# Releasing weight loads earlier, waiting for them by quarters, one pass for both up products, and a transpose copy moved ahead of two x tiles

## The chip, the cores and the metric

The kernel runs on all 8 cores of one Trainium2 chip. Each core works on its own 16 of the 128 channels, and no core waits for another. The metric is the device time of the slowest core in microseconds (us), taken as the median over runs.

## What is computed

The input x has shape (32, 128, 2048): batch, channel, position. With `K` a convolution kernel per channel, a sum over 64 decaying modes, the reference is

```
y    = (causal convolution of x with K) + x * D, masked to each batch entry's length
q, s = dynamic_quant(bf16(y) * inv)            # per token: scale = max|.|/127, round; once for gate, once for up
h    = clip(silu(q_g @ w_gate.T * s_g * s_wgate) * (q_u @ w_up.T * s_u * s_wup), -10, 10)
q, s = dynamic_quant(bf16(h) * inv_inter)
out  = x + q @ w_down.T * s * s_wdown
```

A token is one (batch, channel) pair; its feature vector is the 2048 positions. The hidden size is 1024. w_gate, w_up and w_down hold 2048 x 1024 values each, the same on every core. They come as float32 and are converted to bf16 by the load itself.

## The kernel before

A core's 512 tokens are worked through in four groups (m or g = 0 to 3) of 4 channels x 32 batch entries = 128 tokens. Every engine has its own instruction list, written out by hand, and executes it strictly in the order written; the engines meet only through semaphores.

For each group the convolution comes first. Two 128-position blocks make a superblock. `within` multiplies the x tiles (`u_of`, high and low half-precision parts) by a Toeplitz table `tab_t`, which is read back from a DRAM scratch `kpad` after the kernel K was written there. `states`, `double(g, n)` and `from_states` carry a recurrent state over seven superblocks: each `double(g, n)` on TensorE waits for a high part of state n from ScalarE (`high_states`) and a low part from VectorE (`low_states`), and adds to the PSUM tile of the next one. `y_rows` takes the result to SBUF, `turn_y` transposes it, and VectorE runs `scaled` (times the smoothing row), `largest` (maximum over 2048 values) and `scale`. Rounding is done on ScalarE for the gate half and on GpSimd for the up half, `turn_q` transposes the rounded values, and `turned_q` on ScalarE copies them to `qT`.

The dense part of a group follows. `gate_up(m, n)` with n = 0, 1 makes the two 512-wide halves of the gate product and with n = 2, 3 those of the up product, 16 matmuls each. The dictionary `steps` names `double` calls of the next group that are put in behind a given k. VectorE's `gate`, `up`, `inner` and `largest_inner`, ScalarE's `silu` and `rounded_inner`, and GpSimd's `weighted` turn the products into the rounded hidden values. `turn_inner` transposes these, `turned_inner` on ScalarE copies them into `tab_t`'s room, and `down(m, n)` makes four 512-wide pieces of the output. `down(0, 0)` waits for the five loads of w_down with one semaphore, `wd_in`. VectorE's `result` scales each piece and adds the residual.

Weights are loaded from GpSimd's queue, in this order: the first two quarters of w_gate (`load_w(0, 0)`, `load_w(0, 4)`) at the start; then GpSimd waits for the first table and issues

```python
pool.wait_ge(tt_in[0], 16)
load_w(0, 8)
load_w(0, 12)
for k in range(0, NB, 4):
    load_w(1, k)
```

and goes on to its own arithmetic (`make_d(2)`, `low_part`, ...), with the five `load_wd` calls further on in its list. w_gate's four quarters count on one semaphore (`w_in[0]`), w_up's on another (`w_in[1]`); the first `gate_up` of each product waits for all four. x tiles, tables, residual tiles and stores are issued from the sync engine's queue: it waits for K's write (`k_out`), issues `load_t(0)`, `load_t(1)` and three x tiles of group 2, then waits for the next release. The x tiles of group 3 are read by `high_part(3, c)` on ScalarE and `low_part(3, c)` on VectorE (c = 0, 1) or GpSimd (c = 2, 3).

Of the kernel before, what the change touches and what calls it, by code (L numbers as in the profile page):

```python
# [22 lines left out]
NB = L // P  # L23
CPG = P // B
# [21 lines left out]
SPREADS = ROWS + 8  # L46
# [11 lines left out]
def program(nc, x_tok, x_conv, lens, params, d_row, w_gate, s_gate, w_up, s_up, w_down, s_down, inv_gate, inv_up,  # L58
            inv_inter, out):
    ctx = ExitStack()  # L60
    with ctx:
# [6 lines left out]
        def sem(name):  # L68
            return ctx.enter_context(nc.semaphore(name))
# [4 lines left out]
        wg = sb("wg", [P, NB, INNER], BF16)  # L74
# [219 lines left out]
        spread_done = sem("spread_done")  # L294
        spread_out = sem("spread_out")
        len_in = sem("len_in")
        w_in = [sem(f"w_in{s}") for s in range(2)]
        wd_in = sem("wd_in")
        id_step = sem("id_step")
        id_ready = sem("id_ready")  # L300
# [34 lines left out]
        k_out = sem("k_out")  # L335
# [159 lines left out]
        def _(pool):  # L495
# [4 lines left out]
                ins.then_inc(pool_step, 1)  # L500
                pool.wait_ge(pool_step, steps[0])

            def load_w(g, k):
                w, src = ((wg, w_gate), (wu, w_up))[g]
                pool.dma_start(w[:, k:k + 4, :], src[k:k + 4, :, :].rearrange("k p n -> p k n")).then_inc(w_in[g], 16)  # L505

            def load_wd(k, count):
                pool.dma_start(wd[:, k:k + count, :],
# [135 lines left out]
                pool.wait_ge(rs_ready, 2 * i + 2)  # L644
                pool.tensor_scalar(xs[:, 1, :], xs[:, 1, :], rs[:, 1:2], ROUND, ALU.mult, ALU.add).then_inc(t_ready[1], 1)  # L645

            pool.wait_ge(tt_in[0], 16)
            load_w(0, 8)
            load_w(0, 12)
            for k in range(0, NB, 4):  # L650
# [48 lines left out]
        def _(act):  # L699
            def high_part(g, c):  # L700
                n = CPG * g + c
                act.wait_ge(x_in[SLOT[n]], 16 * slot_loads(n))
                if room_before[g] is not None:
                    act.wait_ge(conv_done, CPG * room_before[g] + c + 1)
                act.activation(u_of[g][:, c, 0, :], x_slots[SLOT[n]], ACT.Copy).then_inc(u_hi, 1)  # L705
# [8 lines left out]
            def high_c(g):  # L714
                act.wait_ge(d_ready, g - 1)
                if room_before[g] is not None:
                    act.wait_ge(conv_done, CPG * (room_before[g] + 1))
                act.activation(tab_c_of[g][:, :, 0, :], d_of[g].rearrange("p h a c -> p h (a c)"),
                               ACT.Copy).then_inc(c_hi, 1)
# [56 lines left out]
            def turned_inner(m):  # L776
                for half in range(2):
                    part = slice(INNER // 2 * half, INNER // 2 * half + INNER // 2)
                    act.wait_ge(qiT_done, 2 * m + half + 1)
                    act.activation(qiT_of[m % 2].rearrange("p k t -> p (k t)")[:, part], qiT_ps[m][half].bitcast(I16),  # L780
                                   ACT.Copy).then_inc(qiT_sb, 1)
# [135 lines left out]
            turned_q(1, 1)  # L917
            rounded_inner(0)
            high_c(3)
            high_part(3, 2)  # L920
            high_part(3, 3)
            turned_inner(0)
            silu(1, 0)
            silu(1, 1)
            high_b(3, 0)
# [27 lines left out]
        def _(dve):  # L953
# [328 lines left out]
            def up(m, n):  # L1282

                part = slice(512 * n, 512 * n + 512)
                hg, hb, _ = hidden(m)
                dve.wait_ge(gu_done, 4 * m + n + 3)
                dve.wait_ge(weighed, 2 * m + n + 1)
                if n == 0 and m == 2:

                    dve.wait_ge(qT_done, 4 * m + 6)  # L1290
                dve.scalar_tensor_tensor(out=hb[:, part], in0=gu_ps[m][2 + n], scalar=sc[:, m % 2, 1:2],
                                         in1=hg[:, part], op0=ALU.mult, op1=ALU.mult).then_inc(u_scaled, 1)
# [80 lines left out]
            largest(1, 0)  # L1373
            scale(1, 0)
            low_states(2, 2)
            up(0, 0)

            dve.wait_ge(qT_done, 4)
            scaled(1, 1)
            low_states(2, 3)  # L1380
            inner(0, 0)
            low_states(2, 4)
            up(0, 1)
            largest_inner(0, 0)
            low_states(2, 5)
            inner(0, 1)
            low_states(2, 6)
            largest(1, 1)
            scale(1, 1)
            largest_inner(0, 1)  # L1390
# [74 lines left out]
        def _(pe):  # L1465
# [147 lines left out]
            def gate_up(m, n, steps={}):  # L1613

                g, half = n // 2, n % 2
                if half == 0 and m == 0:
                    pe.wait_ge(w_in[g], 16 * (NB // 4))
                    if g == 0:

                        pe.wait_ge(spread_out, SPREADS)  # L1620
                    else:

                        pe.wait_ge(y_ready, 2 * CPG)
                if m == GROUPS - 1:
                    pe.wait_ge((g_scaled, u_scaled)[g], 2 * (m - 1) + half + 1)
                elif m > 1:
                    pe.wait_ge(o_ready, 4 * (m - 1) + n + 1)
                elif m == 1 and n == 2:

                    pe.wait_ge(tb_ready, 2 * GROUPS)  # L1630
                w = (wg, wu)[g]
                for k in range(NB):
                    if half == 0 and k % (NB // 2) == 0:
                        pe.wait_ge(qT_sb, 4 * m + 2 * g + k // (NB // 2) + 1)
                    last = pe.matmul(gu_ps[m][n], qT[:, g, k, :],  # L1635
                                     w[:, k, 512 * half:512 * half + 512], start=(k == 0), stop=(k == NB - 1))
                    if k in steps:

                        double(*steps[k])
                last.then_inc(gu_done, 1)  # L1640

            def turn_inner(m):
                pe.wait_ge(ti_ready, m + 1)
# [114 lines left out]
            states(2)  # L1758
            turn_y(1)
            double(2, 0)  # L1760
            gate_up(0, 2, {7: (2, 1)})
            gate_up(0, 3, {1: (2, 2), 12: (2, 3)})
            turn_q(1, 0)
            double(2, 4)
            within(2, 0)
# [87 lines left out]
```

## Time and profile before

| what | us |
|---|---|
| median of 3 runs | 208.55 (207.77 to 209.01) |
| the profiled execution, its own time | 207.96 |
| its span on the slowest core (core 5) | 206.2 |
| spans of the 8 cores | 203.1 to 206.2 |
| TensorE busy on core 5 | 179.8 (87%) |
| VectorE busy | 140.6 (68%) |
| ScalarE busy | 91.4 (44%) |
| GpSimd busy | 82.7 (40%) |

The profile is of one execution, and its rows are those of core 5 where nothing else is said. Times in it start at the span's start. The time outside the span is 207.96 - 206.2 = 1.8 us. PE is TensorE, PEld its weight loads, DVE VectorE, ACT ScalarE, POOL GpSimd and SP SyncE; PEq, POOLq and SPq are their queues. L505 is line 505 of the kernel. The software queue q0 carries what GpSimd issues, the hardware queue q1 what SyncE issues.

### The profile page before, as it was taken

The numbers are of one execution on the slowest core, as the hardware profiler recorded it, in microseconds if no ns is written. First come the engines' busy times: TensorE is split into PE (matmuls) and PEld (weight loads), VectorE is DVE, ScalarE is ACT, GpSimd is POOL, SyncE is SP. The second block draws the span as 40 slices with busy tenths as digits, with TensorE's granted clock in tenths as the row PEclk, the third lists the DMA queues.
The fourth block names the chain that finished last, engine by engine and source line by source line (L and its number), as shares of the span: only waits on it lengthen the run. The fifth ranks groups of instructions, "written<-read, shape, count | busy, mean of one in ns | idle before, by whom it ended". The sixth has DMA issues, their size and how long they took to land.

```text
span 206.2 us, 3588 instructions; the slowest of 8 cores (203.1 to 206.2 us)
## 1 busy us (share of the span) xinstructions
PE 179.8 (87%) x1368; PEld 103.0 (50%) x1368; DVE 140.6 (68%) x295; ACT 91.4 (44%) x169; POOL 82.7 (40%) x105
## 2 busy tenths in 40 slices
PE   0999798999769999019999989999899999999991
PEld 0333185567535498004566636666654455444551
DVE  6999998979962321902996679973479957158643
ACT  2499964566573383004377252553720353240200
POOL 7649400805956925940008484300000070040772
PEclk9999999999988999958999999999999999999999
DMA  2999915999999999999999802475002377000144
GB/s 59 208 178 228 215 49 105 187 166 181 184 182 169 237 173 164 169 152 162 167 177 159 228 12 102 102 199 109 5 0 102 83 155 273 0 2 0 72 186 153
DMA packets 14695, 28.11 MB, mean 136 GB/s; under 512 B 1724, under 2 KB 4044, under 8 KB 14422
## 3 DMA queue, kind: packets, MB, share of 16 engines
q0 software_dynamic: 5328, 12.58, 39.5%
q1 hardware_dynamic: 9350, 15.29, 27.9%
q8 instruction: 11, 0.18, 0.4%
q14 instruction: 6, 0.05, 0.1%
HBM read 36.24 MB, written 4.22 MB: 196 GB/s over the span
## 4 chain that ended last, share of the span: by engine, by line
PE 46%; DVE 23%; DMA 18%; another core or an unknown queue 4%; ACT 3%; issue 3%; POOL 0%; SPq 0%
PE y_ps L1635 12%; DMA wg<-w_gate 11%; PE mm_ps L1635 7%; PE s_ps L1678 5%; DMA x_stage<-x_conv 3%; PE mm_ps L1678 3%; PE y_ps L1678 3%; DVE amax L1262 3%; PE s_ps L1635 3%; DMA tab_t<-kpad 3%; PE tp_ps L1609 2%; PE y_ps L1560 2%; DVE u L1182 2%; PE y_ps L1573 2%
## 5 line engine op out<-in xcount | busy, mean ns | idle before, releaser
L1635 PE MATMUL y_ps<-wu,qT 128*128 128x512 bf16 x128 | 31.0, 392 | 8.9 <-DMA wu<-w_up 8.9
L645 POOL TENSOR_SCALAR xs<-xs,rs 128x2048 f32<-128x2048 f32 x4 | 7.9, 1970 | 55.9 <-DVE rs L1271 55.9
L1255 DVE TENSOR_TENSOR xs<-tp_ps,inv_gu 128x1024 f32<-128x1024 bf16 x16 | 18.6, 1219 | 7.4 <-PE tp_ps L1590 7.4
L1635 PEld LDWEIGHTS y_ps<-wu,qT 128*128 128x128 bf16 x128 | 12.1, 100 | 22.2 <-DMA wu<-w_up 9.0
L1635 PE MATMUL mm_ps<-wg,qT 128*128 128x512 bf16 x96 | 21.4, 379 | 0.0
L733 ACT ACTIVATE xst<-s_ps,sign 128x128 f16<-128x128 f32 x21 | 7.7, 367 | 30.1 <-PE s_ps L1537 27.9
L1133 DVE SCALAR_TENSOR_TENSOR xst<-s_ps,sign,xst 128x128 f16<-128x128 f32 x21 | 7.3, 348 | 18.2 <-ACT xst L733 18.2
L1262 DVE TENSOR_REDUCE amax<-xs 128x1 f32<-128x2048 f32 x8 | 18.2, 2275 | 0.0
L767 ACT ACTIVATE qT<-tp_ps 128x1024 bf16<-128x1024 int16 x14 | 13.7, 1020 | 4.2 <-PE tp_ps L1609 4.0
L640 POOL TENSOR_TENSOR q_gate<-q_gate,sw_u 128x512 f32<-128x512 f32 x8 | 10.0, 1275 | 11.9 <-ACT q_gate L774 11.9
L1635 PEld LDWEIGHTS mm_ps<-wg,qT 128*128 128x128 bf16 x96 | 9.3, 98 | 10.6
L744 ACT ACTIVATE y<-y_ps 128x512 bf16<-128x512 f32 x16 | 9.2, 599 | 6.7 <-PE y_ps L1573 6.7
L1678 PE MATMUL mm_ps<-wd,tab_t 128*128 128x512 bf16 (+1 forms) x56 | 12.0, 364 | 0.0
L750 ACT ACTIVATE xs<-xs,rs 128x2048 f32<-128x2048 f32 x3 | 6.0, 1999 | 13.2 <-DVE rs L1271 13.2
L1696 PE MATMUL tp_ps<-wd,pick 10*128 10x512 f32 x8 | 7.4, 1072 | 4.7 <-DMA wd<-s_down 4.7
L1537 PEld LDWEIGHTS s_ps<-xst,lam 128*128 128x128 f16 x216 | 7.2, 96 | 7.8 <-issue 6.2
L1678 PE MATMUL s_ps<-wd,tab_t 128*128 128x512 bf16 (+1 forms) x48 | 10.0, 361 | 1.0 <-ACT tab_t L780 1.0
L1635 PE MATMUL s_ps<-wg,qT 128*128 128x512 bf16 x32 | 9.2, 434 | 1.5 <-DMA wg<-w_gate 1.5
L1560 PE MATMUL y_ps<-u,tab_t 128*128 128x512 f16 x36 | 9.7, 378 | 0.9 <-ACT y L744 0.9
L1537 PE MATMUL s_ps<-xst,lam 128*128 128x32 f16 x216 | 8.1, 176 | 1.7 <-DVE xst L1133 1.4
L505 POOL DMA_DIRECT2D wg<-w_gate x4 | 3.3, 836 | 14.8 <-DMA tab_t<-kpad 14.2
L705 ACT ACTIVATE u<-x_stage 128x512 f16<-128x512 f32 x9 | 5.4, 624 | 8.4 <-DMA x_stage<-x_conv 8.3
(243 smaller groups left out, 390.1 us busy)
## 6 DMA issues: line engine op xcount, KB each, us to landing
wg<-w_gate POOLq DMA_DIRECT2D x4, 1024.0 KB, 16.9
wu<-w_up POOLq DMA_DIRECT2D x4, 1024.0 KB, 41.9
wd<-w_down POOLq DMA_DIRECT2D x3, 1024.0 KB, 29.4
x_stage<-x_conv SPq DMA_DIRECT2D x9, 256.0 KB, 8.9
inv_gu<-x_tok SPq DMA_DIRECT2D x2, 1024.0 KB, 10.0
out<-inv_gu SPq DMA_DIRECT2D x7, 256.0 KB, 2.6
tab_t<-kpad SPq DMA_DIRECT2D x3, 512.0 KB, 5.7
qT<-x_conv SPq DMA_DIRECT2D x4, 256.0 KB, 9.7
```

The source lines that it names most:

```text
L640: pool.tensor_tensor(out=gate, in0=gate, in1=sw_u[:, part], op=ALU.mult).then_inc(weighed, 1)
L645: pool.tensor_scalar(xs[:, 1, :], xs[:, 1, :], rs[:, 1:2], ROUND, ALU.mult, ALU.add).then_inc(t_ready[1], 1)
L733: act.activation(xst_of[g][:, 0, :, B * a:B * b], s_of[g][:, :, B * a:B * b], ACT.Copy, scale=sign[:, 0:1]).then_inc(x_hi[g % 2], 1)
L744: act.activation(y[:, :, c, :], y_ps[:, c % 2, :].rearrange("p (i b) -> p i b", b=B), ACT.Copy, scale=1.0 / KSCALE).then_inc(y_ready, 1)
L767: act.activation(qT[:, n // 2, 8 * (n % 2):8 * (n % 2) + 8, :].rearrange("p k t -> p (k t)"), qT_ps[i][n].bitcast(I16), ACT.Copy).then_inc ...
L1255: last = dve.tensor_tensor(out=xs[:, g, part], in0=tp_ps[:, half, :], in1=inv_gu[:, g, part], op=ALU.mult)
L1262: dve.tensor_reduce(amax[:, g:g + 1], xs[:, g, :], axis=AX.X, op=ALU.max, apply_absolute_value=True).then_inc(amax_ready, 1)
L1537: last = pe.matmul(s_of[g][:, c, B * n + B:B * n + 2 * B], lam_of[g][:, w, c, :, :].rearrange("p f n -> p (f n)"), xst_of[g][:, v, c, B * ...
L1560: pe.matmul(y_ps[:, s, :], tab_t_g[:, c, 0:P, w], u[:, c, v, :], start=(w == 0 and v == 0), stop=False, skip_group_check=True)
L1635: last = pe.matmul(gu_ps[m][n], qT[:, g, k, :], w[:, k, 512 * half:512 * half + 512], start=(k == 0), stop=(k == NB - 1))
L1678: last = pe.matmul(dn_ps[m][n][:, 0:width], qiT_of[m % 2][:, k, :], wd[:, k, first:first + width], start=(k == 0), stop=(k == KIN - 1))
L1696: pe.matmul(spread_ps[home(n)], pick[:, n:n + 1].to_broadcast([ROWS, P]), rows_t, start=True, stop=True).then_inc(spread_done, 1)
```

## The change

- GpSimd waits for `k_out` (K's write to DRAM) and not for `tt_in[0]` (the first table, read back from there) before it issues the last two quarters of w_gate and the four of w_up.
- Each quarter of w_gate and of w_up has a semaphore of its own, and the first pass over each waits for a quarter when its k comes. The waits for `spread_out` and `y_ready` stay ahead of the passes.
- `up_both(0, ...)` replaces `gate_up(0, 2)` and `gate_up(0, 3)`: for each k it issues the matmul of both halves. The interleaved calls are `double(2, 1)`, `(2, 2)`, `(2, 3)` behind k = 3, 7, 11.
- VectorE's order follows: `up(0, 0)` and `up(0, 1)` stand behind `low_states(2, 4)`.
- On ScalarE `turned_inner(0)` moves ahead of `high_part(3, 2)` and `high_part(3, 3)`.

```diff
-        w_in = [sem(f"w_in{s}") for s in range(2)]
+        wg_in = [sem(f"wg_in{s}") for s in range(4)]
+        wu_in = [sem(f"wu_in{s}") for s in range(4)]
...
-            def load_w(g, k):
-                w, src = ((wg, w_gate), (wu, w_up))[g]
-                pool.dma_start(w[:, k:k + 4, :], src[k:k + 4, :, :].rearrange("k p n -> p k n")).then_inc(w_in[g], 16)
+            def load_w(g, k, count=4):
+                w, src, landed = ((wg, w_gate, wg_in), (wu, w_up, wu_in))[g]
+                pool.dma_start(w[:, k:k + count, :], src[k:k + count, :, :].rearrange("k p n -> p k n")
+                               ).then_inc(landed[k // 4], 16)
...
-            pool.wait_ge(tt_in[0], 16)
+            pool.wait_ge(k_out, 16)
...
             high_c(3)
+            turned_inner(0)
             high_part(3, 2)
             high_part(3, 3)
-            turned_inner(0)
...
-            up(0, 0)
 
             dve.wait_ge(qT_done, 4)
             scaled(1, 1)
             low_states(2, 3)
+            low_states(2, 4)
+            up(0, 0)
+            up(0, 1)
             inner(0, 0)
-            low_states(2, 4)
-            up(0, 1)
+            low_states(2, 5)
             largest_inner(0, 0)
-            low_states(2, 5)
+            low_states(2, 6)
             inner(0, 1)
-            low_states(2, 6)
...
+                    if m == 0 and n == 0 and k % 4 == 0:
+                        pe.wait_ge(wg_in[k // 4], 16)
...
+            def up_both(m, steps):
+
+                pe.wait_ge(y_ready, 2 * CPG)
+                for k in range(NB):
+                    if k % 4 == 0:
+                        pe.wait_ge(wu_in[k // 4], 16)
+                    if k % (NB // 2) == 0:
+                        pe.wait_ge(qT_sb, 4 * m + 2 + k // (NB // 2) + 1)
+                    for half in range(2):
+                        last = pe.matmul(gu_ps[m][2 + half], qT[:, 1, k, :], wu[:, k, 512 * half:512 * half + 512],
+                                         start=(k == 0), stop=(k == NB - 1))
+                        if k == NB - 1:
+                            last.then_inc(gu_done, 1)
+                    if k in steps:
+
+                        double(*steps[k])
...
-            gate_up(0, 2, {7: (2, 1)})
-            gate_up(0, 3, {1: (2, 2), 12: (2, 3)})
+            up_both(0, {3: (2, 1), 7: (2, 2), 11: (2, 3)})
```

## Rows read from the trace of the kernel before

**Rows 1.** The chain that ended last: start us, us, what.

```profile
30.96 5.71 DMA tab_t<-kpad
...
82.83 8.88 another core or an unknown queue
91.75 3.29 PE y_ps L1635 x8
```

**Rows 2.** Stretches: busy us (x) of each engine, PEclk, DMA share, GB/s.

```profile
33.00:36.00 3.00, 2.54 (x31) 1.21 (x32) 2.25 (x6) 0.73 (x2) 0.00 (x0) 1.00 0.91 169
36.00:42.00 6.00, 5.76 (x67) 3.01 (x68) 5.24 (x11) 3.08 (x8) 4.54 (x6) 1.00 1.03 188
42.00:48.00 6.00, 6.00 (x55) 4.48 (x53) 4.94 (x9) 3.93 (x8) 0.00 (x0) 1.00 1.04 154
48.00:54.00 6.00, 6.00 (x47) 3.73 (x45) 5.51 (x6) 4.26 (x8) 5.04 (x3) 1.00 1.10 200
54.00:82.00 28.00, 24.74 (x260) 17.08 (x258) 11.08 (x20) 14.95 (x25) 17.58 (x17) 0.94 1.06 184
82.00:92.00 10.00, 1.04 (x19) 0.67 (x17) 5.26 (x7) 0.37 (x1) 8.10 (x5) 0.79 1.04 160
92.00:117.00 25.00, 24.28 (x219) 14.50 (x218) 16.62 (x25) 12.80 (x18) 6.70 (x4) 0.95 1.04 177
117.00:118.00 1.00, 1.00 (x6) 0.42 (x5) 1.00 (x2) 0.00 (x0) 0.00 (x0) 1.00 0.67 248
```

**Rows 3.** Issues by line L508 (w_down), and their time to landing.

```profile
L508 POOL DMA_DIRECT2D wd<-w_down x5: 566/721/772, 68.8 to 80.9; - x5
...
DMA to landing us min/median/max: 28.7/32.2/37.2
```

**Rows 4.** TensorE in order of time, 37 to 120 us.

```profile
37.72 0.81 PE L1560 MATMUL y_ps<-u,tab_t 128*128 128x512 f16 x3
...
59.55 2.75 PE L1635 MATMUL s_ps<-wg,qT 128*128 128x512 bf16 x8 [1.47 <-DMA wg<-w_gate]
...
100.85 0.81 PE L1635 MATMUL y_ps<-wu,qT 128*128 128x512 bf16 x3
109.95 1.05 PE L1609 MATMUL tp_ps<-ident,xs 128*128 128x128 bf16 x16
115.63 3.62 PE L1635 MATMUL mm_ps<-wg,qT 128*128 128x512 bf16 x16
120.24 3.61 PE L1678 MATMUL s_ps<-wd,tab_t 128*128 128x512 bf16 x16 [0.99 <-ACT tab_t L780]
```

**Rows 5.** Vector engine in order of time, 82 to 132 us.

```profile
82.15 2.34 DVE L1255 TENSOR_TENSOR xs<-tp_ps,inv_gu 128x1024 f32<-128x1024 bf16 x2
84.67 2.27 DVE L1262 TENSOR_REDUCE amax<-xs 128x1 f32<-128x2048 f32 x1
...
122.17 0.76 DVE L1337 SCALAR_TENSOR_TENSOR s_ps<-s_ps,sc_i,sw_d 128x512 f32<-128x512 f32 x1 [1.22 <-PE s_ps L1678]
...
131.64 0.33 DVE L1133 SCALAR_TENSOR_TENSOR xst<-s_ps,sign,xst 128x128 f16<-128x128 f32 x1
```

**Rows 6.** ScalarE in order of time: the x tiles, a wait, the copy of the turned values.

```profile
47.76 1.14 ACT L705 ACTIVATE u<-x_stage 128x512 f16<-128x512 f32 x2
...
55.21 2.19 ACT L756 ACTIVATE xs<-xs,rs 128x1024 f32<-128x1024 f32 x2 [1.53 <-DVE rs L1271]
...
118.31 1.30 ACT L705 ACTIVATE u<-x_stage 128x512 f16<-128x512 f32 x2 [3.81 <-DMA x_stage<-x_conv]
119.52 1.07 ACT L780 ACTIVATE tab_t<-s_ps 128x512 bf16<-128x512 int16 x2
```

**Rows 7.** The sync engine's issues in order of time, and the landings of tables (L409).

```profile
31.95 1.61 SPq L405 DMA_DIRECT2D x_stage<-x_conv  x2
...
110.41 1.77 SPq L405 DMA_DIRECT2D x_stage<-x_conv  x2
...
DMA to landing us min/median/max: 4.4/7.1/13.7
```

More of the change, by code:

```diff
@@ L1616, in gate_up @@
                 if half == 0 and m == 0:
[L1617 to L1623, printed above, removed]
+                    pe.wait_ge(spread_out, SPREADS)
                 if m == GROUPS - 1:
```

## The prediction

> **What bounds the kernel now.** I read the chain of waits first, then the stretches, then each engine's list around the waits the change touches. The chain runs through three transfers: the first table (5.71 us from 30.96), the weights released behind it and, from 82.83 on, 8.88 us which the chain gives to an unknown queue, ahead of line L1635 on `y_ps`, the first up product, which waits for w_up's loads [rows 1]; later a wait for an x tile of group 3 [rows 6]. That looks like 9 us of TensorE idle waiting to be taken. The stretches say what stands behind it. From 33 us on the 16 DMA engines are busy all the time: share 0.91, then 1.03 to 1.10 in every stretch to 117 us; only then 0.67 [rows 2]. So until about 118 us there is a second bound beside the engine lists: the transfers themselves. The last thing in that stream is w_down, five loads in GpSimd's queue behind w_up. The last is issued at 80.9 and the longest takes 37.2 us, so it lands by 118.1 [rows 3]. TensorE's first `down` starts at 120.24 [rows 4]. Between what TensorE needs and when it takes it there are 2.1 us, and no more. This pair, 118.1 and 120.24, decides the case: everything won ahead of it can shorten the kernel only by what lies between them.
>
> **The release.** The table lands at 30.96 + 5.71 = 36.67; K's write was there at 30.96. The six weight loads are issued 5.7 us earlier. What would they find? From 33 to 36 us the engines already carry tables and x tiles at a share of 0.91, and from 36 on they are full [rows 2]. The unused part is 3 x 0.09 = 0.3 us. The early weights therefore don't add work done; they take their turns from tables and x tiles, which finish later, and the sum of all bytes ends when it did. Earlier landing of the last w_up quarter: between 0 (91.75 stays) and 5.7 us (if sharing cost nothing); I take 0.3. Bytes per second speak a little for more: 154 GB/s in the stretch from 42 to 48, which is mostly weights, 169 and 188 with tables and tiles, 200 in a mixed one [rows 2]. These count what is written, and a converted weight writes half of what it reads, so I don't take this as a gain, but keep it as a rival.
>
> The Trainium skill says the same of the engines as these shares do: by "DMA: Bandwidth & Descriptors", section "Issuing engines are not separate DMA queues", transfers started by different engines run on the same 16 and interleave. By it the gain of the release is what idle there was; if instead the two queues had room of their own, w_up would be 5.7 us earlier. The share above 1 while both kinds are queued agrees with the former.
>
> What gets later: the first table is used at 37.72, 1.05 us after landing [rows 4]. A table that shares takes up to 13.7 us against 5.7 [rows 7]; but the weights' first bytes follow their issue with a delay, and the table's are mostly gone, so I take 0 to 1 us late. The second table isn't read until the second group. Two x tiles of group 2, issued from 31.95 [rows 7] and read by ScalarE at 47.76 [rows 6], stand behind it in the queue. They may come 0 to 3 us late; ScalarE is strictly in order and has 1.53 us of waiting at 55.21 [rows 6] to lose. At 59.55 the gate product waits 1.47 us for w_gate's last quarter [rows 4], and this wait goes. So the start of the gate product moves by between -1.5 and +2; taken, 0. Even +2 is covered by the 8.9 us wait for w_up.
>
> **The up pass.** Now it starts at 91.75, when all four quarters are there, and its last matmul ends at 100.85 + 0.81 = 101.66 [rows 4]. It takes 9.9 us, of which 32 matmuls at full clock are 32 x 0.216 = 6.9 (16 in 3.62 at best shows 0.22 each [rows 4]); the rest is the slow clock (8 matmuls in 3.29 us instead of 1.73 [rows 1]) and waits for states. With a semaphore for each quarter the pass starts at 82.8 on quarters that have landed. Its doubles wait for VectorE: `scaled(1, 0)` 2.34, `largest` 2.27, `scaled(1, 1)` 2.34 [rows 5] and about 1 us of small operations from 82.15 on put `double(2, 3)` at 90.1, behind k = 11. The last 8 matmuls wait for the last quarter, 91.5, and end at 93.2: 8.4 us earlier. The order of halves within k costs nothing (the same 32 matmuls and weight loads). Both halves end together, so VectorE does `up` twice, `inner`, three small ones, `inner` and `largest(1, 1)` behind 93.2: about 8.5 us, then GpSimd's rounding 2.0. `turn_q(1, 1)` comes at 103.9 instead of 109.95, 6 us earlier, and the second gate product, which ends at 115.63 + 3.62 = 119.25 now [rows 4], at about 113.3.
>
> **The turn ahead of the x tiles.** ScalarE waits 3.81 us for x tile (3, 2), and `turned_inner(0)` stands behind it, at 119.52, which makes TensorE wait 0.99 us [rows 4, 6]. Moved ahead it costs nothing on ScalarE and gives that 0.99 us; it is the piece without which the rest could not show.
>
> **Where it ends.** TensorE stands before the first `down` at 113.3, ready, and waits for w_down. Its landing was at most 118.1. But x tiles (3, 2), (3, 3) and two residual tiles, now issued from 110.41 on [rows 7] and partly served when the weights are through, are issued some 6 us earlier and share with w_down throughout. The engines' work is nearly complete at 118 either way (0.67 in the us after 117 [rows 2]); w_down can't end later than all of it plus a straggler. Bounds 118.1 and 119.5; taken, 118.6, that is 0.5 late, as three of four tiles now get their turns first. `down(0, 0)` starts at 118.7 instead of 120.24: 1.5 us. Behind it stands VectorE's `result(0, 0)`, which already waits 1.22 us for it [rows 5], with VectorE's list unbroken up to the state at 131.64 and TensorE dense from there to the end, so these 1.5 us arrive at the end. Less 0.2 for a slower first matmul or two: 1.3. Against the profiled execution: 207.96 - 1.3 = 206.7, which is itself 0.6 under the median of the runs; against the median 208.55 - 1.3 = 207.3.
>
> **Rivals.**
> *The slow clock moves with the wait.* The row of 82 to 92 us shows TensorE nearly idle and the granted clock at 0.79 over the stretch [rows 2]; the first 8 matmuls behind it took 1.56 us more than at full clock. If TensorE idles some 5 us before `down`, the same 1.56 us are paid there, before `result(0, 0)`: 1.5 - 1.6 gives 208.5, no change. For it: the wait just estimated is 113.3 to 118.7. Against it: each us by which the first groups are late shortens this wait. The Trainium skill, "TensorE: Matmul & The Clock Gate", section "HAM oscillation", describes this: a matmul stretch that waits for a transfer starts its next one slow. That rule would take the gain back; the rows at 82 to 95 agree with it, the place before `down` is not shown.
>
> *The weights do come earlier.* If mixing loads raises what the engines move, by some 10% over the 7 us that table and tiles had to themselves and over the shared stretch after, w_down lands 1 to 2.5 us earlier, at 116 to 117: 205.5.
>
> *Slower: w_down later than TensorE took it before.* All four tiles are served before the last w_down bytes and a slow DMA engine adds its share, so it lands at 119.5 or 120, and the idle TensorE starts at half clock: 120.24 becomes 119.8 to 120.1 with 1.56 more, and with other small delays in that second `down`, 0.5 to 1.5 us late: 209.6. It decides from a landing at 119.8 with a slow start (118.7 + 1.56 is 120.3, the break-even). For it: VectorE has only 1.2 us of wait there. Against it: the total of bytes is unchanged.
>
> *The release does nothing and the pass all:* same number as the forecast, since both only feed the wait before `down`.
>
> **The numbers.** Forecast (`down` 1.5 us earlier, clock kept) 0.39, own range 206.7 to 207.8; slow clock 0.27, at 208.2 to 208.7; weights earlier 0.17; slower 0.17. A measurement tells 0.5%, 1.0 us, from no change. The forecast is faster by that in 0.28 of its 0.39, the second is "same", the third faster: faster 0.45, same 0.37, slower 0.18. Range 204.9 to 209.6.
>
> **What would show it.** Right: the transfers' share at 1 from 33 to 118 as before; TensorE's wait at 83 to 92 replaced by at most 2 us near 90; a new wait for w_down before the first `down`, of 3 to 5 us; that `down` at 118 to 119 on core 5; granted clock 1.0 there. Wrong: w_up's last quarter landing well before 91, w_down before 117, ScalarE standing at the x tiles near 47 us for more than 3 us, or a late first table shown as a wait at 37.7.

## The result: slightly slower, and the profile after

The changed kernel takes 209.46 us (median of 10 runs, 208.69 to 211.46), the one before 208.62 (10 runs, 207.29 to 209.16). The ratio over the single runs is 1.0069, 95% interval 1.0042 to 1.0096: slower by 1.4 us on average, though the medians are only 0.84 us apart. The forecast was 207.3. A few executions of some kernels fall into a slower state of the chip; all ratios leave those out. The profiled execution took 209.37 us and its span is 207.6, on core 1 (before: core 5).

The chain of waits of the changed kernel, core 1 (start, us, what):

```profile
80.24 38.78 DMA wd<-w_down
119.07 6.03 PE s_ps L1694 x16
125.12 0.77 DVE s_ps L1339
...
132.87 0.34 DVE xst L1135
```

The 8.88 us ahead of `y_ps` [rows 1] are gone. In their place the chain goes through w_down's last load, and behind it 16 matmuls take 6 us. Its stretches, core 1, to be laid beside [rows 2]:

```profile
33.00:36.00 3.00, 2.43 (x35) 1.26 (x32) 1.86 (x4) 0.74 (x2) 2.90 (x4) 1.00 0.87 169
...
42.00:48.00 6.00, 5.09 (x31) 3.02 (x32) 4.21 (x8) 3.47 (x7) 0.00 (x0) 1.00 0.96 174
...
82.00:92.00 10.00, 7.36 (x70) 3.40 (x67) 7.72 (x11) 3.36 (x5) 7.48 (x5) 1.00 1.07 165
92.00:117.00 25.00, 18.61 (x166) 11.60 (x164) 17.34 (x24) 12.27 (x19) 8.14 (x5) 1.00 1.03 177
117.00:118.00 1.00, 0.00 (x0) 0.00 (x0) 0.00 (x0) 1.00 (x2) 0.96 (x1) 0.55 0.86 260
118.00:119.00 1.00, 0.00 (x0) 0.00 (x0) 0.00 (x0) 0.00 (x1) 1.00 (x2) 0.50 0.47 168
119.00:124.00 5.00, 4.93 (x12) 1.75 (x13) 1.26 (x2) 0.00 (x0) 3.63 (x4) 0.51 0.02 7
```

From 82 to 92 us TensorE is now busy for 7.36 us where it was for 1.04, at the full clock instead of 0.79. From 117 to 119 it does nothing, the granted clock falls to 0.5, and it stays at 0.51 while the first `down` runs. The transfers end a little later than before: the share is 0.86 after 117 us and then 0.47, where the kernel before had 0.67 [rows 2] and then 0.20 on core 5:

```profile
118.00:119.00 1.00, 1.00 (x6) 0.39 (x4) 1.00 (x2) 0.65 (x2) 0.00 (x0) 1.00 0.20 76
```

The weights' first issue on GpSimd, w_down's issues with their time to landing, and TensorE in order of time, all core 1:

```profile
31.36 1.58 POOL L506 DMA_DIRECT2D wg<-w_gate  x2 [7.82 <-DMA kpad<-q_gate]
```

```profile
L510 POOL DMA_DIRECT2D wd<-w_down x5: 566/721/772, 68.8 to 80.2; - x5
...
DMA to landing us min/median/max: 29.1/31.3/38.8
```

```profile
89.58 0.45 PE L1539 MATMUL s_ps<-xst,lam 128*128 128x32 f16 x12 [0.33 <-DVE xst L1135]
91.36 1.90 PE L1650 MATMUL y_ps<-wu,qT 128*128 128x512 bf16 x8 [1.33 <-DMA wu<-w_up]
...
103.11 1.05 PE L1611 MATMUL tp_ps<-ident,xs 128*128 128x128 bf16 x16 [1.00 <-issue]
108.79 3.62 PE L1634 MATMUL mm_ps<-wg,qT 128*128 128x512 bf16 x16
119.07 6.01 PE L1694 MATMUL s_ps<-wd,tab_t 128*128 128x512 bf16 x16 [6.66 <-DMA wd<-w_down]
```

The second gate product ends at 108.79 + 3.62 = 112.4 instead of 119.25. The first `down` starts at 119.07 instead of 120.24, but its two pieces of `s_ps` take 6.01 us where they took 3.61 [rows 4]. VectorE passes that on; its list, core 1:

```profile
122.70 0.76 DVE L1339 SCALAR_TENSOR_TENSOR s_ps<-s_ps,sc_i,sw_d 128x512 f32<-128x512 f32 x1 [8.60 <-PE s_ps L1694]
...
125.12 0.76 DVE L1339 SCALAR_TENSOR_TENSOR s_ps<-s_ps,sc_i,sw_d 128x512 f32<-128x512 f32 x1 [0.93 <-PE s_ps L1694]
...
132.87 0.33 DVE L1135 SCALAR_TENSOR_TENSOR xst<-s_ps,sign,xst 128x128 f16<-128x128 f32 x1
```

`result(0, 0)` runs at 122.70 after 8.60 us of idle (before: 122.17 after 1.22), and the first state of group 3 at 132.87 (before: 131.64) [rows 5]. Single cores differ by up to several us, so the comparisons below use means of the eight cores of one profiled execution each (us). "wu in" and "wd in" are the landings of the last load of w_up and of w_down. The last column counts the cores whose granted clock falls at some time between 6 us ahead of `result(0, 0)` and 15 us behind the first state of group 3:

```text
kernel                wu in   wd in   first down  16 matmuls of  result(0,0)  first state  clock
                                      starts at   s_ps take      at           of group 3   falls on
before                90.16  116.17   118.58      3.62           120.50       129.98       0
after                 90.54  117.64   117.68      5.61           121.18       131.07       8
filled wait           92.08  119.19   119.43      4.02           121.68       131.24       2
after, late release   91.81  118.50   118.55      5.68           122.11       132.02       8
turn alone            91.62  118.11   119.62      3.62           121.55       131.02       0
pass alone            92.21  119.13   119.64      5.74           123.19       133.16       8
after less the pass   90.27  115.86   118.35      3.62           120.28       129.75       0
release alone         89.90  115.46   118.48      3.62           120.41       129.88       0
tiles held            89.63  114.29   114.34      4.93           117.12       128.13       6
all four pieces       90.70  117.49   114.25                     120.72       129.85       8
both pieces in step   91.74  118.72   113.73                     119.25       128.71       4
```

Before, TensorE took w_down 118.58 - 116.17 = 2.41 us after it had landed. Now w_down lands 1.47 us later and is taken at once, so the `down` starts 0.9 us earlier (forecast 1.5). Its 16 matmuls take 2.0 us more, and the first state comes 1.1 us later, which is 2.0 - 0.9. The sets of runs differ: w_up's last load lands between 89.6 and 92.2, and everything behind it moves along. Times of different sets are therefore compared as counted from "wu in", and verdicts go by ratios.

### The profile page after: what moved, and what is told of

The parts are those of the page before. It is cut to its first block, busy times and chain, and to the rows that moved or that the text cites. A ratio compares the mean times of both kernels' runs of the same rounds, so it can differ in the third digit from the quotient of the medians.

```text
span 207.6 us, 3590 instructions; the slowest of 8 cores (202.2 to 207.6 us)
## 1 busy us (share of the span) xinstructions
PE 180.6 (87%) x1368; PEld 103.2 (50%) x1368; DVE 140.7 (68%) x295; ACT 91.8 (44%) x169; POOL 83.8 (40%) x105
## 4 chain that ended last, share of the span: by engine, by line
PE 50%; DVE 21%; DMA 20%; ACT 4%; issue 3%; POOL 0%; POOLq 0%
DMA wd<-w_down 19%; PE y_ps L1634 10%; PE mm_ps L1634 7%; PE s_ps L1694 6%; PE y_ps L1694 3%; PE mm_ps L1694 3%; DVE amax L1264 3%; PE y_ps L1575 3%; PE y_ps L1562 3%; PE mm_ps L1499 3%; DVE wd L1123 2%; PE tp_ps L1611 2%; PE s_ps L1634 2%; PE s_ps L1539 2%; DVE xs L973 2%
## 5 line engine op out<-in xcount | busy, mean ns | idle before, releaser
L1634 PE MATMUL y_ps<-wu,qT 128*128 128x512 bf16 x96 | 22.0, 379 | 0.0
L1694 PE MATMUL s_ps<-wd,tab_t 128*128 128x512 bf16 (+1 forms) x48 | 12.4, 421 | 6.7 <-DMA wd<-w_down 6.7
L1634 PEld LDWEIGHTS y_ps<-wu,qT 128*128 128x128 bf16 x96 | 9.0, 98 | 9.4
L1694 PEld LDWEIGHTS s_ps<-wd,tab_t 128*128 128x128 bf16 x48 | 5.2, 110 | 13.8 <-DMA wd<-w_down 7.2
L611 POOL TENSOR_TENSOR wd<-z_room 128x1024 f32<-128x1024 f32 x2 | 3.8, 1930 | 14.1 <-DVE wd L1149 14.1
## 6 DMA issues: line engine op xcount, KB each, us to landing
wd<-w_down POOLq DMA_DIRECT2D x3, 1024.0 KB, 29.6
```

What stands on the lines that cost most here:

```text
L1634: last = pe.matmul(gu_ps[m][n], qT[:, g, k, :], w[:, k, 512 * half:512 * half + 512], start=(k == 0), stop=(k == NB - 1))
L1694: last = pe.matmul(dn_ps[m][n][:, 0:width], qiT_of[m % 2][:, k, :], wd[:, k, first:first + width], start=(k == 0), stop=(k == KIN - 1))
```

## The experiments

Each ratio is to the kernel before, run on the same chip beside it, with its 95% interval. The changed kernel ran beside it in a set of its own; the first four experiments shared a chip, and so did each later set. A difference between ratios of two sets is less sure than one within a set.

**Is it the clock?** Ahead of `down(0, 0)` 20 extra matmuls run into a bank that nobody reads, which adds work and changes nothing else:

```diff
             gate_up(1, 1)
+            for _ in range(20):
+                pe.matmul(y_ps[:, 1, :], ident[:, :], wg[:, 0, 0:512], start=True, stop=True, skip_group_check=True)
             down(0, 0)
```

> The changed kernel with 20 extra matmuls (128x512, into a free PSUM bank, their result unused) between the second gate product of group 1 and the first down. Theory A (TensorE idles before the first down until w_down lands, falls to half clock there, and pays for it in the down matmuls): the 4.3 us of extra work fit into the 5 to 7 us of waiting, the first down still starts at about 119 where it did, but its 16 matmuls take 3.6 us and not 6.0; the kernel gets 1.5 to 2.4 us faster than the changed one, to about 207.5, ratio to the kernel before 0.993 to 0.998. Theory B (the loss comes from elsewhere, as from the early release holding back tables and x tiles): no gain, ratio 1.007, or up to 1.015 where a core has less than 4.3 us to wait.

Measured: 0.9987 (0.9963 to 1.0011), 209.98 against 209.68 us. TensorE in order of time and a stretch of core 6, then TensorE of core 5, the slowest:

```profile
113.02 4.48 PE L1793 MATMUL y_ps<-wg,ident 128*128 128x512 bf16 x20
119.43 3.63 PE L1694 MATMUL s_ps<-wd,tab_t 128*128 128x512 bf16 x16 [1.93 <-DMA wd<-w_down]
...
118.00:122.00 4.00, 2.57 (x12) 1.19 (x13) 0.63 (x1) 0.70 (x2) 4.00 (x4) 1.00 0.09 32
```

```profile
111.76 4.48 PE L1793 MATMUL y_ps<-wg,ident 128*128 128x512 bf16 x20
...
119.24 5.31 PE L1694 MATMUL s_ps<-wd,tab_t 128*128 128x512 bf16 x16 [3.00 <-DMA wd<-w_down]
```

On core 6 the wait left is 1.93 us, the clock stays at 1.00 and the 16 matmuls take 3.63, as on five other cores; on core 5 the wait is 3.00 and they take 5.31, on core 1 it is 3.31 and they take 5.11. On this chip the weights come later as a whole ("wu in" 92.08 instead of 90.54), so the table's column for `result(0, 0)` is no earlier. Counted from "wu in" it is: 121.68 - 92.08 = 29.6 us, against 121.18 - 90.54 = 30.6 in the changed kernel and 30.3 in the one before. The ratio is 0.8% below that of the changed kernel, about 1.7 us, which is the size of the whole loss; the expectation was a little more (0.993 to 0.998). The two kernels that ran beside it with the slow start, late release and pass alone, stand at 1.0042 and 1.0059. The 0.9 us won ahead of `down` (0.4%) were not seen as a gain.

**Is it the release, the turn or the pass?** One with the late release put back, and the turn and the pass (with its semaphores) each alone:

```diff
-            pool.wait_ge(k_out, 16)
+            pool.wait_ge(tt_in[0], 16)
```

> The changed kernel with only the release put back (GpSimd waits for the first table again). Theory A: the transfer engines are full either way, w_down lands within 0.5 us of where it did, the wait and the slow clock before the first down stay, ratio to the kernel before 1.005 to 1.009. Theory B (the early release is what costs): the loss goes, ratio at or under 1.000.

```diff
             high_c(3)
+            turned_inner(0)
             high_part(3, 2)
             high_part(3, 3)
-            turned_inner(0)
```

> The kernel before with only the copy of the turned hidden values moved ahead of the two x tiles. Theory A: the 0.6 to 1.0 us for which TensorE waited for that copy on four of eight cores goes, TensorE doesn't idle long enough to lose its clock, and w_down has landed by then: ratio 0.995 to 0.999. Theory B (moving it delays x tiles, and these the states of group 3): ratio 1.002 or more.

Pass alone is the changed kernel with the wait on `tt_in[0]` and with `turned_inner(0)` behind the x tiles again.

> The kernel before with the semaphores by quarters, both up products in one pass and VectorE's new order, but the old release and the copy behind the x tiles. Theory A: TensorE reaches the first down some 6 us earlier than before, waits for w_down 4 to 6 us, starts it at half clock: ratio 1.004 to 1.009, as the whole change. Theory B: the pass by itself is a gain that the release took back, ratio 0.990 to 0.997.

Later, on another chip, came the changed kernel with the two `gate_up` passes and VectorE's old order in place of the joint pass (release and turn are left), and the same without the turn:

```diff
-            up_both(0, {3: (2, 1), 7: (2, 2), 11: (2, 3)})
+            gate_up(0, 2, {7: (2, 1)})
+            gate_up(0, 3, {1: (2, 2), 12: (2, 3)})
```

> The changed kernel with the two up products in two passes again, both behind all four quarters of w_up, and VectorE's old order: what stays is the early release and the copy ahead of the x tiles. Theory A: TensorE waits 8 to 9 us before the up products as in the kernel before and has no wait before the first down: ratio 0.996 to 1.001. Theory B (the early release costs by itself): 1.003 or more.

> The kernel before with only the release moved (and a semaphore for each quarter, but all four awaited before the up product). Theory A: full transfer engines either way: w_up's last quarter lands within 0.5 us of where it did, ratio 0.998 to 1.002. Theory B: held back tables and x tiles cost, 1.003 or more. Theory D (the release really brings the weights earlier, as hoped for): w_up 1 us or more earlier, 0.995 or less.

Measured, all against the kernel before:

```text
release  turn  pass   ratio    interval
-        yes   -      0.9991   0.9966 to 1.0015
-        -     yes    1.0059   1.0038 to 1.0079
yes      -     -      1.0025   1.0000 to 1.0050
-        yes   yes    1.0042   1.0023 to 1.0061
yes      yes   -      1.0026   1.0004 to 1.0047
yes      yes   yes    1.0069   1.0042 to 1.0096
```

The two rows with the release and without the pass are of the later set, the last row is of the changed kernel's own. Pass alone came as expected; turn alone and late release lie just outside their ranges, and the two later rows between their two theories. The pass costs 0.6% alone, 0.5% with the turn and 0.4% with turn and release. TensorE at the first `down` shows why, pass alone (core 1), late release (core 7), turn alone and no pass (core 6 each):

```profile
121.52 5.11 PE L1694 MATMUL s_ps<-wd,tab_t 128*128 128x512 bf16 x16 [5.51 <-ACT tab_t L782]
```

```profile
119.78 6.10 PE L1694 MATMUL s_ps<-wd,tab_t 128*128 128x512 bf16 x16 [4.20 <-DMA wd<-w_down]
```

```profile
121.66 3.62 PE L1678 MATMUL s_ps<-wd,tab_t 128*128 128x512 bf16 x16
```

```profile
120.90 3.62 PE L1699 MATMUL s_ps<-wd,tab_t 128*128 128x512 bf16 x16
```

In these kernels, wherever the pass is, `down` runs slow behind a wait on all eight cores; wherever it isn't, it takes 3.62 on all eight. In pass alone the last wait to end is on seven cores the one for ScalarE's `turned_inner(0)` behind the x tiles, but w_down had landed only 0.5 us before the `down` started (mean), so the wait would have been nearly as long without it. The early release costs 0.25% alone, and across chips 0.35% under the turn and 0.27% under both. Two pairs further down, each on one chip, give 0.28% and 0.21%. All five have the same sign, and each by itself lies at the edge of its interval or inside it. On core 4 of the changed kernel ScalarE stands at the x tiles of group 2 (ScalarE in order of time):

```profile
51.18 0.63 ACT L707 ACTIVATE u<-x_stage 128x512 f16<-128x512 f32 x1 [2.02 <-DMA x_stage<-x_conv]
```

The mean of that wait over the cores is 0.43 us, and none before. It goes with the release in every kernel traced here: the six with the late release have none on any of their 48 cores, the eleven with the early one have 0.04 to 0.57 us in the mean. But no run moved these tiles alone, and in both pairs on one chip w_down also landed later with the early release, by 0.8 and 0.5 us in one execution each. So the release's cost is measured, and its cause stays open between the two.

**Can w_down land earlier?** SyncE waits for w_down before it issues the two last x tiles of group 3 and two residual tiles:

```diff
-            for c in range(CPG):
+            for c in range(2):
+                load_x(3, c)
+            sp.wait_ge(wd_in, 16 * 5)
+            for c in range(2, CPG):
                 load_x(3, c)
```

> The changed kernel in which the sync engine waits for w_down before it issues x tiles (3, 2), (3, 3) and the two residual tiles. Theory A2 (w_down lands about 1.5 us later in the changed kernel than it could, as these four tiles, now issued earlier, are served ahead of its last bytes): w_down lands 1.5 to 2.5 us earlier, at 115 to 117 by core, the first down starts that much earlier, still at half clock; the tiles then come after it, as in the kernel before, and cost nothing as the copy of the turned values stands ahead of them. Ratio to the kernel before 0.998 to 1.003. Theory B2 (all bytes take their turns alike, and the tiles are small beside w_down): w_down within 0.5 us of where it was, ratio 1.005 to 1.009, and above it if the tiles come too late for group 3.

Measured: 0.9985 (0.9965 to 1.0006). TensorE and the chain of core 1:

```profile
115.60 3.63 PE L1697 MATMUL s_ps<-wd,tab_t 128*128 128x512 bf16 x16 [1.99 <-DMA wd<-w_down]
```

```profile
115.95 4.85 DMA x_stage<-x_conv
120.82 0.63 ACT u L710
121.45 1.04 ACT q_gate L779 x2
```

w_down comes at about 114.3, 3.3 us earlier. The weights are 0.9 us earlier in this set anyway; from "wu in" to "wd in" it is 24.7 us instead of 27.1. So about 2.4 us of w_down's delay came from those tiles, which shared the engines with it. In the two kernels of the same set without the pass it is 25.6. On core 1 the wait is 1.99 us and the `down` runs at full clock, as on two other cores; on five it is still lost (waits of 3.05 to 3.80 us). The chain has moved to the held tile, which lands 4.85 us after its issue and holds up ScalarE, and TensorE waits for the first state instead, now with nothing to do; there the clock falls after all. TensorE of core 1:

```profile
129.84 0.45 PE L1542 MATMUL s_ps<-xst,lam 128*128 128x32 f16 x12 [2.12 <-DVE xst L1138]
130.14 1.59 PE L1637 MATMUL y_ps<-wu,qT 128*128 128x512 bf16 x6
...
131.89 2.72 PE L1637 MATMUL y_ps<-wu,qT 128*128 128x512 bf16 x6
```

Six matmuls of this kind take 1.46 us in the changed kernel at the same place. Together with ten extra matmuls ahead of `down`:

> The changed kernel with the four tiles held back, and 10 extra matmuls (2.2 us, results unused) ahead of the first down, whose wait was 2 to 4 us there. Theory A: the clock stays on all cores where five of eight still lost it, the first two down pieces take 3.6 us and not 4.9 on average: ratio 0.3 to 0.6% under that of the tiles held back alone (0.9985), so 0.993 to 0.996. Theory E (the tiles are the next wait): no change against it, 0.997 to 1.000.

Measured: 1.0028 (1.0004 to 1.0052), outside both expected ranges. The 16 matmuls take 3.63 on all eight cores, so the clock was kept at `down`, and yet nothing was gained. ScalarE of core 1 shows the wait for the held tile:

```profile
121.46 0.63 ACT L710 ACTIVATE u<-x_stage 128x512 f16<-128x512 f32 x1 [8.59 <-DMA x_stage<-x_conv]
```

On all eight cores the first state of group 3 comes 8.6 us after the last held tile's landing, and the same on all cores of the two kernels with held tiles further down: that tile bounds the path there, whatever `down` does. Why the held tiles alone stood at 0.9985 on their chip and this one at 1.0028 on another is open.

**Can the wait be worked in?** Each load of w_down gets a semaphore, and all four pieces of `down(0, ·)` run k by k in the order of landing, so that `turn_b(3)` and `states(3)` come behind them:

```diff
-            down(0, 0)
-            down(0, 1)
+            down_all()
             turn_b(3)
-            down(0, 2)
-            down(0, 3)
```

> The changed kernel with a semaphore for each of w_down's five loads and the four down pieces of group 0 in one pass, k in the order of landing (6, 7, 5, 0, 1, 2, 3, 4), the transposes of turn_b(3) behind it. Theory A: the idle time before the first down is filled by 20 to 28 of the 32 matmuls, the clock stays at full or nearly so, and behind the last landing (119) only 4 to 8 matmuls, 0.9 to 1.7 us, remain; all four pieces are done by 121 and not by 130. VectorE then starts on its results some 4 us earlier: ratio 0.978 to 0.988. Theory C (what stands behind the first down is VectorE's own list, not TensorE's): the first result still comes 3 to 4 us earlier, but its list of 9 us up to the first state is unchanged, so the gain is no more than that of the first result, and part of it is lost at the next transfer: ratio 0.985 to 0.995.

Measured: 1.0079 (1.0048 to 1.0110), where 0.995 was the worst expected. TensorE, then VectorE, core 2:

```profile
110.92 3.62 PE L1634 MATMUL mm_ps<-wg,qT 128*128 128x512 bf16 x16
...
116.29 0.61 PE L1703 MATMUL s_ps<-wd,tab_t 128*128 128x512 bf16 x2 [1.75 <-DVE q_gate L1281]
```

```profile
122.76 0.76 DVE L1339 SCALAR_TENSOR_TENSOR s_ps<-s_ps,sc_i,sw_d 128x512 f32<-128x512 f32 x1 [6.53 <-PE s_ps L1703]
```

Pieces 2 and 3 need banks that VectorE's `gate` frees only at 116, so 1.75 us of the start were lost, and then all 32 matmuls, though at full clock, stood before the first result: it came at 122.76 and VectorE had waited 6.53 us. That alone makes it no worse than the changed kernel (120.72 against 121.18 in the mean). What does is that the dense work is used up: TensorE then waits twice for VectorE, and the clock falls there, on all eight cores. Six matmuls that take 1.46 us in the changed kernel take 2.56 on core 2:

```profile
126.94 2.46 PE L1527 MATMUL s_ps<-u,tab_b 128*128 128x224 f16 x24 [2.22 <-DVE tab_b L1143]
...
132.38 0.45 PE L1539 MATMUL s_ps<-xst,lam 128*128 128x32 f16 x12 [2.12 <-DVE xst L1135]
132.68 2.56 PE L1634 MATMUL y_ps<-wu,qT 128*128 128x512 bf16 x6
```

With only the two pieces whose banks are free:

```diff
+            def down_pair():
+                order = ((6, 0), (7, None), (5, 1), (0, 2), (1, None), (2, 3), (3, None), (4, 4))
+                pe.wait_ge(qiT_sb, 2)
+                for at, (k, landed) in enumerate(order):
+                    if landed is not None:
+                        pe.wait_ge(wd_in[landed], 16)
+                    for n in range(2):
...
-            down(0, 0)
-            down(0, 1)
+            down_pair()
```

> The changed kernel with a semaphore for each of w_down's five loads and the first two down pieces of group 0 in one pass, k in the order of landing; the other two pieces stay behind turn_b(3). Unlike the pass over all four it needs nothing from VectorE's gate products. Theory A: 14 of the 16 matmuls (3 us) run before the last landing, TensorE idles 2 to 4 us and not 5 to 7, the clock mostly stays, and the first result comes some 0.5 us after the landing of w_down and not 3.5 us after it: 2 to 3 us earlier than in the changed kernel, ratio to the kernel before 0.990 to 0.997. Theory C (TensorE's start isn't what sets VectorE's list): no better than the changed kernel, 1.005 or more.

Measured: 0.9899 (0.9868 to 0.9930), 207.23 against 209.59 us; again in another set 0.9882 (0.9851 to 0.9914). TensorE and VectorE of core 7:

```profile
112.89 2.32 PE L1702 MATMUL s_ps<-wd,tab_t 128*128 128x512 bf16 x10
...
116.60 1.04 PE L1702 MATMUL s_ps<-wd,tab_t 128*128 128x512 bf16 x4 [1.39 <-DMA wd<-w_down]
...
119.98 1.03 PE L1702 MATMUL s_ps<-wd,tab_t 128*128 128x512 bf16 x2 [2.34 <-DMA wd<-w_down]
```

```profile
120.63 0.76 DVE L1339 SCALAR_TENSOR_TENSOR s_ps<-s_ps,sc_i,sw_d 128x512 f32<-128x512 f32 x1 [5.88 <-PE s_ps L1702]
```

14 of 16 matmuls are done before the last load lands; two are left, and though slow they take only 1.03 us. The long wait has become several short ones, and `result(0, 0)` comes at 119.25 in the mean, 1.9 us before the changed kernel's though w_down lands 1.1 us later here. The clock still falls on four of the eight cores, core 7 among them.

**Together with the other levers.** Pair and held tiles; the same with the late release; pair with the late release; pair with only the residual tiles held:

> The same pass over two pieces, and the two x tiles and two residual tiles held back until w_down has landed. Theory A: both gains, in so far as they don't meet: w_down lands 2 to 3 us earlier, so the pass hardly waits; the first result at 115 to 117; ratio 0.980 to 0.990. Theory E (the tiles held back become the next wait: x tiles land 5 us behind w_down, at 120 to 121, and states(3) waits for their low parts): 0.993 to 1.000.

> The same with the release put back behind the first table. If the early release costs 0.2% by itself, as two kernels suggested, this one is 0.2 to 0.3% under the one before it; if those two only scattered, the same within 0.2%.

> The changed kernel with the pass over two down pieces by w_down's loads, and the release put back behind the first table. If the early release costs 0.2 to 0.3% by itself (x tiles of group 2 late at ScalarE), this one is that much under the same kernel with the early release, run beside it; if it costs nothing, the two agree within 0.2%; if it helps, it is above it by 0.2% or more.

> The same kernel as the one with the pass over two down pieces, again, beside the other two: ratio to the kernel before 0.987 to 0.993, as it was.

> The same pass, and only the two residual tiles held back behind w_down, not the x tiles that ScalarE stands at. If w_down's landing still bounds this kernel and the tiles' bytes delay it, it lands some 1 us earlier and nothing waits for what was held: 0.2 to 0.5% under the kernel beside it. If it is bounded by other things, the same within 0.2%.

Measured: 1.0037 (1.0013 to 1.0062), 1.0009 (0.9984 to 1.0034), **0.9861 (0.9831 to 0.9891)**, the repeat 0.9882, and 0.9867 (0.9839 to 0.9894). Holding the x tiles undoes the pair's gain, by 1.4% on one chip, as ScalarE of core 0 shows in the first of them:

```profile
123.64 1.29 ACT L711 ACTIVATE u<-x_stage 128x512 f16<-128x512 f32 x2 [10.20 <-DMA x_stage<-x_conv]
```

`silu(1, ·)` and `high_b(3, 0)` stand behind that wait in ScalarE's list. The expectation for the pair with held tiles (at worst 1.000) missed this. Late release against early is 0.28% under the pair with held tiles and 0.21% under the pair, as expected from the release's cost. Late release with the pair, 206.85 against 209.88 us, is the lowest ratio of the case; it beats both kernels, but its margin over the pair alone (0.2%), and that of the held residuals (0.15%, expected 0.2 to 0.5), lie inside the intervals. With the residuals held w_down landed 1.6 us earlier than in the repeat, and the time hardly moved, which suggests that its landing is no longer all that bounds this kernel. In this kernel and in late release with the pair the clock falls on one core of eight.

## Why the prediction was wrong

**The step that failed** is the forecast's "(`down` 1.5 us earlier, clock kept)", and in it above all the deduction of "0.2 for a slower first matmul or two". The runs showed 2.0 us lost to the clock in that term's place (16 matmuls in 5.61 us instead of 3.62). The wait that takes the clock was the forecast's own claim, 3 to 5 us for w_down, and was 5.2 in the mean and 6.66 on core 1; having worked out such a wait, it had no row that spoke for a kept clock, and its one row of a long wait (82 to 92 us) showed a lost one.

The other term that was off is the landing of w_down, taken as 0.5 us later than before: it was 1.47 us later in the mean, which leaves 2.41 - 1.47 = 0.94 us of the 1.5. With 0.9 - 2.0 the sum gives 1.1 us later, as the eight-core mean of the first state has it, and the ratio of the filled wait confirms the second term from the other side.

The text had this mechanism as its rival at 208.5, with 1.56 us taken from the 8 matmuls of the up pass [rows 1]. That was mis-sized: the first `down` is 16 matmuls in front of results that VectorE needs one by one, and on core 1 the clock stayed at 0.51 from 119 to 124 us.

The time came out where the slower rival had it, at 209.6: a later landing and a slow start. In part this is luck. The landing on the slowest core, 119.03, lay below the 119.8 from which the rival was to decide, and the slow start, 2.4 us there instead of 1.56, made up for it. The 119.8 doesn't follow from the prediction's own figures either: with 1.56 us of slow start the break-even with 120.24 is a landing near 118.7, as its own bracket says.

The Trainium skill, "TensorE: Matmul & The Clock Gate", section "HAM oscillation — how this bites in real kernels", says that matmuls behind a long wait for a transfer start on the slow clock, each time anew. The trace agrees for the long waits: 6.01 us for 16 matmuls behind 6.66 us. The last section has shorter ones, behind which the cores differ.

**The release** was to bring w_up's last quarter 0.3 us: right, it brought next to nothing. GpSimd issues at 31.36 instead of 36.96, and the last quarter's 8 matmuls start at 91.36 instead of 91.75, on different cores; the mean landing of that quarter is 90.54 against 90.16. The Trainium skill, "DMA: Bandwidth & Descriptors", section "Issuing engines are not separate DMA queues", says that transfers of all issuing engines share 16 engines and interleave; the share, 0.96 to 1.07 in the stretches shown above between 42 and 117 us, agrees. The rival that mixing moves more bytes found nothing: in the two pairs on one chip w_down landed later with the early release, not earlier. That x tiles of group 2 "may come 0 to 3 us late" was right in size (2.02 on core 4). That this is covered was not right in full: the release costs about 0.3%.

**The up pass**, ending at 93.2, `turn_q(1, 1)` at 103.9, gate product done at 113.3: 93.3 (91.36 + 1.90), 103.11 and 112.4. Its order of doubles behind VectorE held. TensorE had won 6.9 us by there between these two cores (119.25 to 112.4) and 5.8 in the mean of eight, and nearly all of it went into the wait, 5.2 us in the mean.

**The turn** was to give 0.99 us, as "the piece without which the rest could not show". Alone it is 0.9991, no measurable gain; without it the last wait is for ScalarE (5.51 us on core 1), and pass and turn together are 0.17% better than pass alone, inside the intervals. Right in place, below what can be told in size.

**w_down** at 118.6, `down` at 118.7: 119.03 and 119.07 on core 1, and 113.8 on core 5, for which it was said; 117.6 and 117.7 in the mean. The reason given, tiles served first, is shown by the run that held them. As a delay it was 1.47 us in the mean, three times the forecast's 0.5, or 1.1 us counted from "wu in"; this is one execution of each kernel.

## What to carry to other kernels

When two bounds lie 2 us apart, work made faster ahead of the second turns into a wait, and a TensorE wait of some us isn't free: price the matmuls right behind it at half clock and count all that are issued until the clock is back. Look for the next wait too: work pulled forward to fill one leaves the next one empty, and the clock can fall there. Before speeding up the front, give the waiting stage something to do in pieces as its data lands, here a semaphore per load and k in the order of landing, over no more output pieces than have their banks free. Holding other loads back for the late one only pays if whoever reads the held ones is not next on the path.

## What the runs showed that was not expected

The length of a wait did not by itself decide whether the clock was lost. On core 4 of the changed kernel the up pass waits 2.89 us for w_up's last quarter, and its 8 matmuls take 3.59 us; on core 1 the wait was 1.33 and they took 1.90. TensorE and the stretch of core 4:

```profile
92.36 3.59 PE L1650 MATMUL y_ps<-wu,qT 128*128 128x512 bf16 x8 [2.89 <-DMA wu<-w_up]
```

```profile
92.00:96.00 4.00, 3.65 (x11) 1.44 (x12) 0.44 (x1) 0.00 (x0) 0.00 (x0) 0.50 1.07 154
```

The same place in the kernel with the filled wait, core 7 and core 6:

```profile
93.41 3.32 PE L1650 MATMUL y_ps<-wu,qT 128*128 128x512 bf16 x8 [2.78 <-DMA wu<-w_up]
```

```profile
92.35 1.68 PE L1650 MATMUL y_ps<-wu,qT 128*128 128x512 bf16 x7 [3.36 <-DMA wu<-w_up]
```

Behind 2.78 us the clock was lost on one core, behind 3.36 us it was kept on another. The kernel with the tiles held shows the same at `down`: lost behind 3.05 us (core 7), kept behind 3.25 (core 0). And on its core 1 six matmuls ran in 1.59 us behind a wait of 2.12 us and the next six in 2.72: the clock fell after the wait had ended. So a shortened wait can still leave the clock lost, a single core can't show that it is safe, and what decided between these cores is not shown.
